# Attention 1: value products of two groups at a time between the fills of scores

### Which function is being tuned?

```python
def _L1_attn_ref(x, w_qkv, w_out, b_out, gamma, beta):      # H = 16 heads of HD = 8
    qkv = (x @ w_qkv).reshape(Bx, Sx, H, 3 * HD)
    ...
    scores = einsum('bhqd,bhkd->bhqk', q, k) / sqrt(HD)
    w = relu(scores)
    attn = w / (sum(w, axis=-1, keepdims=True) + KERN_EPS)
    out = einsum('bhqk,bhkd->bhqd', attn, v)
    out = out.transpose(0, 2, 1, 3).reshape(Bx, Sx, D)
    y = x + (out @ w_out + b_out)
    return layernorm(y) * gamma + beta

x = x + 0.5 * _L1_ffn_ref(_layernorm(x), ...)
x = x + _L1_attn_ref(_layernorm(x), ...)
x = x + 0.5 * _L1_ffn_ref(_layernorm(x), ...)
```

### Which lines change?

The value groups keep their order and their work; only their slots move. Groups 2 and 3, 4 and 5, and so on are queued in pairs, where 12 of them were queued one at a time before (groups 0 and 1, and 14 and 15, were in pairs already).

| groups | 0, 1 | 2, 3 | 4, 5 | 6, 7 | 8, 9 | 10, 11 | 12, 13 | 14, 15 |
|---|---|---|---|---|---|---|---|---|
| slots before | 5, 5 | 9, 10 | 12, 15 | 16, 18 | 20, 22 | 25, 27 | 28, 31 | 46, 46 |
| slots after | 5, 5 | 10, 10 | 15, 15 | 18, 18 | 22, 22 | 27, 27 | 31, 31 | 46, 46 |

```diff
-PV1_AT = (5, 5, 9, 10, 12, 15, 16, 18, 20, 22, 25, 27, 28, 31, 46, 46)
+PV1_AT = (5, 5, 10, 10, 15, 15, 18, 18, 22, 22, 27, 27, 31, 31, 46, 46)
 TAKE1_AT = (17, 50)
```

### What did one profiled run look like?

How to read it: one execution, slowest core, us unless ns; L and a number is a source line. 1 busy time by engine, 2 the same in 40 slices (tenths; PEclk the granted TensorE clock), 3 DMA queues, 4 the chain that set the end, 5 groups by cost and what they waited for, 6 DMA issues and landing times.

```text
span 339.0 us, 7331 instructions; the slowest of 8 cores (332.4 to 339.0 us)
## 1 busy us (share of the span) xinstructions
PE 297.5 (88%) x2388; PEld 252.5 (74%) x2388; DVE 235.2 (69%) x598; ACT 215.2 (63%) x416; POOL 101.3 (30%) x124
## 2 busy tenths in 40 slices
PE   2699999977999859698788999999989997999994
PEld 2578798966666638587677899999856555999994
DVE  2675487988877546377676778767755767897673
ACT  3674255646544634167646889777758794888882
POOL 4432022014221120044602262643430040735323
PEclk9999999999999996789999999999999999999999
DMA  6942305000000102738575130220000000200300
GB/s 134 291 134 52 76 19 106 3 0 3 2 0 2 46 4 66 148 90 214 139 174 135 55 119 1 65 65 0 2 0 2 2 3 31 97 2 26 117 3 15
DMA packets 18278, 20.72 MB, mean 61 GB/s; under 512 B 3650, under 2 KB 14274, under 8 KB 18242
## 3 DMA queue, kind: packets, MB, share of 16 engines
q1 hardware_dynamic: 18242, 20.25, 22.6%
HBM read 19.33 MB, written 0.92 MB: 60 GB/s over the span
## 4 chain that ended last, share of the span: by engine, by line
PE 59%; DVE 15%; issue 8%; DMA 7%; ACT 6%; POOL 4%; SPq 1%; POOLq 0%; ACTq 0%; DVEq 0%
PE pair L635 11%; PE pair L641 10%; PE pair L640 10%; PE pair L770 6%; DMA wb<-weights 4%; DVE rmax L1368 2%; PE pair L921 2%; PE pair L891 2%; PE bank L635 2%; PE bank L942 2%; PE bank L641 2%; PE bank L640 2%; PE bank L977 1%; DVE h_lo L1265 1%; PE pair L961 1%
## 5 line engine op out<-in xcount | busy, mean ns | idle before, releaser
L635 PE MATMUL pair<-xnT_hi,w_hi 128*128 128x256 f32 x226 | 77.1, 341 | 3.4 <-DVE w_lo L1154 3.1
L640 PE MATMUL pair<-xnT_lo,w_hi 128*128 128x256 f32 x218 | 62.9, 289 | 0.0
L641 PE MATMUL pair<-xnT_hi,w_lo 128*128 128x256 f32 x218 | 62.9, 289 | 0.0
L1265 DVE TENSOR_TENSOR h_lo<-hid,h_hi 128x512 fp32r<-128x512 f32 x56 | 43.6, 783 | 12.2 <-ACT h_hi L1088 11.7
L1084 ACT ACTIVATE hid<-pair,bias 128x256 f32<-128x256 f32 x104 | 47.3, 475 | 7.4 <-PE pair L641 5.7
L1080 ACT ACTIVATE gate<-pair,bias 128x256 f32<-128x256 f32 x64 | 29.2, 471 | 32.4 <-PE pair L641 24.9
L635 PEld LDWEIGHTS pair<-xnT_hi,w_hi 128*128 128x128 f32 x226 | 45.4, 201 | 5.7 <-issue 3.2
L770 PE MATMUL pair<-hid,w_down 128*128 128x256 f32 x128 | 40.0, 403 | 5.0 <-DVE hid L1259 4.7
L640 PEld LDWEIGHTS pair<-xnT_lo,w_hi 128*128 128x128 f32 x218 | 43.4, 199 | 1.2
L641 PEld LDWEIGHTS pair<-xnT_hi,w_lo 128*128 128x128 f32 x218 | 43.1, 198 | 0.0
L635 PE MATMUL pair<-h_hi,w_hi 128*128 128x256 f32 x128 | 37.8, 296 | 0.6 <-DVE h_lo L1265 0.3
(11 more groups left out here) (223 smaller groups left out, 675.9 us busy)
## 6 DMA issues: line engine op xcount, KB each, us to landing
wb<-weights SPq DMA_DIRECT2D x20, 256.0 KB, 5.0
stage<-in_w SPq DMA_DIRECT2D x16, 256.0 KB, 4.5
wb<-weights SPq DMA_DIRECT2D x8, 512.0 KB, 4.8
early<-in_w SPq DMA_DIRECT2D x8, 256.0 KB, 6.8
w_down<-in_w SPq DMA_DIRECT2D x4, 256.0 KB, 6.8
stage<-in_wa SPq DMA_DIRECT2D x4, 256.0 KB, 6.0
heads<-aT SPq DMA_DIRECT2D x2, 256.0 KB, 2.2
x<-in_x SPq DMA_DIRECT2D x2, 128.0 KB, 3.6
```

What stands on the lines that cost most here:

```text
L635: eng.matmul(o, w_hi_, v_hi, start=start, stop=False, **kw)
L640: eng.matmul(o, w_hi_, v_lo, start=False, stop=False, **kw)
L641: return eng.matmul(o, w_lo_, v_hi, start=False, stop=stop, **kw)
L1265: return eng.tensor_tensor(two(h_lo, m), hidden_pair(vt, p), two(h_hi, m).bitcast(F32), ALU.subtract)
```

### What were the times without the change?

| | before |
|---|---|
| time, median of 3 runs | 342.56 us (341.85 to 343.67) |
| profiled execution, its own time | 340.76 us |
| its span, slowest core (core 3) | 339.0 us; the cores have 332.4 to 339.0 us |
| TensorE (PE) busy | 297.5 us, 88% of the span |
| VectorE (DVE) busy | 235.2 us, 69% |
| ScalarE (ACT) busy | 215.2 us, 63% |
| GpSimd (POOL) busy | 101.3 us, 30% |
| chain that ended last | PE 59%, DVE 15%, issue 8%, DMA 7%, ACT 6%, POOL 4% |

### What happened to the run time?

New time over old: 1.0163, so slower.

| | before | after |
|---|---|---|
| time, median of 4 runs each | 342.81 us (341.85 to 343.67) | 348.68 us (346.05 to 350.12) |
| ratio, with its 95% interval | | 1.0163 (1.0096 to 1.0231) |
| profiled execution, its own time | 340.76 us | 350.12 us |
| its span, slowest core | 339.0 us (core 3) | 348.4 us (core 4; the others 340.5 to 345.9 us) |
| TensorE busy | 297.5 us | 303.1 us, 87% |

A forecast was written before the change was run, and what follows sets the result against it. TensorE was taken to bound attention 1 in part, ScalarE following closely. The turn and routing came about 1.2 us later, fewer switches might give part back: plus 0.9 us, 343.4 us, range 341.5 to 345.3.

The forecast's parts named there:

- a walk through TensorE's queue by durations of the trace before: Attention 1: group 7 ends unchanged near 266.1 us; the last fill moves from 277.70 to about 278.9 us.
- A block of 32 value products was put at 1.93 us: Attention 1, TensorE: 32 value products in one block take 1.93 us against twice 1.07 us.
- score fills can't bunch: Attention 1: with three pair buffers, a fill waits for the ReLU three fills back, 0.94 us each.
- a merged pair gains up to 0.6 us of TensorE's time, 3.7 us in all: Attention 1: joining six value blocks to neighbours frees up to 0.6 us each; 3.7 us coming through would give 339.
- nothing is gained or lost up to the take of the first half: Attention 1: group 7 ends where it did, about 266.1 us, so nothing is gained up to the first take.
- the turn behind the last fill and the routing come 1.2 us later: End of attention 1: last fill at about 278.9 us, not 277.70; turn and routing chain about 1.2 us later.
- the ReLUs of fills 14, 26 and 30 would wait for groups queued behind those fills: Attention 1: these ReLUs need groups 4, 10 and 12, behind those fills; fill 26's ReLU starts near 274.2 us.
- The forecast's way to slower: Attention 1: ScalarE idles a whole merged block (1.93 us) at fills 26 and 30, some 3 us in all, 345.6 us.

The follow-up runs named there:

- only the first half merged: Groups 2 to 7 in pairs, groups 8 to 13 one at a time as before, against the kernel before: 343.96 us against 342.83 us, ratio 1.0019.
- the second half alone: Groups 8 to 13 in pairs, groups 2 to 7 one at a time as before, against the kernel before: 349.72 us against 342.83 us, ratio 1.0201.

### Why was the prediction wrong?

The main cause, outright: queueing the value groups in pairs made TensorE wait for ReLUs, 4.1 us where it had waited 0.7 us in attention 1 (from its fill 8 of scores to the next layer norm's turn), which costs 2.8 us even at full clock; and in these waits or right behind them TensorE's clock fell to half on seven of the eight cores of the traced execution, which adds up to 5.5 us more there (30.02 against 24.54 us), 3.4 us on the mean of the eight. With matmuls that nobody reads put into the waits, the clock stayed at 1.00 on all cores, every core took 24.55 to 24.57 us, and the kernel took 345.22 us, a ratio of 1.0077 (1.0037 to 1.0116) where the change has 1.0163 (1.0096 to 1.0231). By these ratios about half of the loss goes to the waits and half to the clock; the intervals leave the shares rough.

- **The clock was left out, and this step failed first.** The forecast of 343.4 us, no higher than 345.3, was a walk through TensorE's queue by durations of the trace before, where the granted clock in this stretch was 1.00 on every core. A block of 32 value products was put at 1.93 us; with the change it took 3.2 to 3.6 us where the clock had just fallen, and 2.3 us where the clock rose again early in the block. The forecast foresaw that score fills can't bunch and that TensorE would stand still behind ReLUs, but counted a wait as its own length only. The Trainium skill, "TensorE: Matmul & The Clock Gate", section "A second HAM failure mode: psum-queue depth-cycling", tells of a kernel in which TensorE's short idle times between groups of matmuls, as it cycles through PSUM banks, let the clock swing between its two levels; the traces of seven of the eight cores agree, with waits of 0.4 to 0.98 us and a clock of 0.50 or 1.00.
- **That a merged pair gains up to 0.6 us of TensorE's time, 3.7 us in all:** not reached. At full clock its busy time in attention 1 fell from 20.94 to 20.41 us, by 0.53 us, and the waits for ReLUs grew by 3.4 us. The 0.6 us was taken from spans that overlap the next work: from start to next start two lone groups take 2.00 us and a block of two 1.86 us, so the block saves 0.14 us, not 0.21. The limit that the forecast named is real: with three pair buffers, three fills go out together and the fourth waits, 0.70 to 0.98 us at four places, with a second wait of 0.4 us behind it at two of them.
- **That nothing is gained or lost up to the take of the first half:** nearly right. With only the first half merged, the stretch grew by 0.57 us on the six cores of full clock; on the two others a fall of the clock made it 1.9 and 2.1 us.
- **That the turn behind the last fill and the routing come 1.2 us later:** right in direction, too small in size. At full clock it came 2.76 us later against fill 8, of which the second half alone makes 2.19 us. The walk by single durations was too short for each cycle of fills and a block: three fills and the fourth's wait take 1.71 us, so four fills and two groups take 4.0 us, where two single groups among as many fills had taken 3.14 us.
- **That the ReLUs of fills 14, 26 and 30 would wait for groups queued behind those fills:** seen, but a small part. At full clock ScalarE waited for value products twice, 1.7 us in all, and with these groups queued one fill earlier the stretch shrank by 0.71 us only, of which 0.15 us was left at attention 1's second projection. The forecast's way to slower, ScalarE idle for a whole block of 1.93 us at fills 26 and 30, found 0.9 us each in its place; its sum of 3 us is near the 2.8 us lost at full clock by luck, for another reason, and it had no fall of the clock in it.
- **What stays open:** why one core of the eight kept its clock. Its trace shows the same waits as that of the slowest core (a whole microsecond with 0.03 us of TensorE's busy time against 0.02 us), and its block took 1.93 us, the other's 3.64 us. With only the second half's groups in pairs the kernel took 349.72 us, a ratio of 1.0201 (1.0139 to 1.0264) that overlaps with that of the whole change, though its traced cores lost 3.7 us on average in attention 1, where those of the change lost 6.2 us; part of its time comes from elsewhere, and whether it is truly as slow these runs don't settle. That more than three pair buffers would take the waits away was not tried.

### What carries over to other kernels?

Before joining short blocks of matmuls, ask whether the buffers between TensorE and the engine that empties PSUM bridge the longer block. Here, with three pair buffers and 0.94 us for a ReLU, the joined blocks turned an even alternation into bursts and waits. Count the burst as a cycle with its wait in it (here 1.71 us for three fills and the wait, 0.43 us for the fourth fill, 1.86 us for the block), not as a sum of busy times. And where a change adds waits of up to a microsecond to a TensorE that was nearly always busy, price the blocks behind them at half clock as well, and look at the granted clock of that stretch on every core.

### What did the runs show of the hardware?

No wait of TensorE in the change's attention 1 was longer than 0.98 us, and yet ahead of value groups 10 and 11 its clock fell to 0.50 on seven of eight cores: on five of them in or right at the end of the lone fill of scores behind a wait of 0.97 or 0.98 us, on two in the fill behind the next wait of 0.41 us. With some pairs queued one fill earlier it fell on two cores half a microsecond into a block behind a single wait of 0.97 us. Two cores with the same waits to 0.01 us differed: one stayed at 1.00, the other went to 0.50 and took 3.64 us for a block of 1.93 us. Twenty-four matmuls of no use, 128x256 each, placed in waits that were there anyway, cost nothing that the stretch shows (24.56 us with them, 24.54 us on the full-clock core without them) and kept the clock at 1.00 on all eight cores.
